# Gated cross-attention and experts: raw rows into the score matmuls with a centred Wq, and the router's logits from x.R and V.R

## The edit

The rows x are transposed as they come. What the norm did is put elsewhere: the mean is taken out of Wq and of R (each column minus its mean over the 512 inputs), and the scores are scaled by 1/std when the bias is added, tile by tile. The centred R stands as 8 more columns beside A (so 85 columns a score matmul), which gives x.R. The logits of ln(x1) are then (x.R + (exponents.(V.R)) / sum) times 1/std of x1; V.R is made once, from V transposed. The second row transpose, its copies, the router's matmuls over xn2 and the transposes of the logits go; xn2 is still made and stored. The biases bq and bk are loaded as columns.

```diff
-                for n, v in enumerate((bq, bk, bv)):
-                    sp.dma_start(bias_s[:, n, :], row(v)).then_inc(small_in, 16)
+                sp.dma_start(bkT[:, :], column(bk), allow_slow_non_contiguous=True).then_inc(bias_in, 16)
+                sp.dma_start(bqT[:, :], column(bq), allow_slow_non_contiguous=True).then_inc(bias_in, 16)
...
+                def second_norm(g):
+
+                    n, tiles = g % 2, slice(g * GT, all_of(g))
+                    spread(g, mv2, mv2_done, veps2, veps2_done, rstd2, rstd2_done)
...
+                    pool.wait_ge(routes_added, g + 1)
+                    pool.tensor_tensor(logits[:, tiles, :], logits[:, tiles, :],
+                                       rstd2[n][:, :].unsqueeze(2).to_broadcast([P, GT, E]), ALU.mult)\
+                        .then_inc(logits_scaled, 1)
...
+                def bias_and_max(g):
...
+                    for j in range(GT):
+                        nc.vector.scalar_tensor_tensor(biased[n][:, j, :], sc[n][:, j, 0:KV], rstd[n][:, j:j + 1],
+                                                       bqK[:, keys], ALU.mult, ALU.add).then_inc(bias_added, 1)
+                    dve.wait_ge(bias_added, all_of(g))
+                    nc.vector.tensor_reduce(negmax[n][:, :], biased[n][:, :, :], AX.X, ALU.max, negate=True)\
+                      .then_inc(negmax_done, 1)
+
+                def routes(g):
...
+                    dve.wait_ge(routes_done, all_of(g))
+                    nc.vector.tensor_tensor(routed[n][:, :, :], rt, rsum[n][:, :].unsqueeze(2).to_broadcast([P, GT, E]),
+                                            ALU.mult).then_inc(routes_weighed, 1)
+                    dve.wait_ge(routes_weighed, g + 1)
+                    nc.vector.tensor_tensor(logits[:, tiles, :], sc[n][:, :, KV:KR], routed[n][:, :, :], ALU.add)\
+                      .then_inc(routes_added, 1)
...
+                        d = i - WQ_T
+                        nc.vector.tensor_reduce(wq_sum[:, d:d + 1], bank(i, H), AX.X, ALU.add).then_inc(centred_dve, 1)
+                        dve.wait_ge(centred_dve, d // 2 + 1)
+                        nc.vector.scalar_tensor_tensor(WqT[:, d, :], wq_sum[:, d:d + 1].to_broadcast([P, H]), -1.0 / H,
+                                                       bank(i, H), ALU.mult, ALU.add).then_inc(copied_dve, 1)
...
+                for s in range(1, NG + 1):
+                    if s < NG:
+                        bias_and_max(s)
+                    if s + 1 < NG:
+                        first_statistics(s + 1)
+                    routes(s - 1)
+                    residual(s - 1)
+                    dve.wait_ge(x1_done, all_of(s - 1))
+                    statistics(s - 1, x1[(s - 1) % 2], stats2, stats2_done, mv2, mv2_done)
...
+                for s in range(1, NG + 1):
+                    act.wait_ge(ex_transposed, all_of(s - 1))
+                    nc.scalar.activation(exT[:, :, :], ep[0:KV, :, :], ACT.Copy).then_inc(exT_ready, 1)
+                    if s + 1 < NG:
+                        rows_out(s + 1)
                     if s < NG:
+                        exponents(s)
+                    if s >= 2:
+                        normalise(s - 2)
+                normalise(NG - 1)
...
+                def rows_in(g):
+
+                    pe.wait_ge(x_in[g % XS], 16 * (g // XS + 1))
+                    for j in range(GT):
+                        if g or j >= 2:
+                            pe.wait_ge(xT_ready, g * GT + j - 1)
+                        for k in range(HC):
+                            last = nc.tensor.transpose(tp[j % 2][:, k, :], xg[g % XS][:, j, k * P:(k + 1) * P], ident[:, :])
+                        last.then_inc(x_transposed, 1)
+
+                def scores(g):
...
+                        for k in range(HC):
+                            last = nc.tensor.matmul(sc[g % 2][:, j, 0:KR], xT[:, j, k, :], AR[:, k, batch_of(g), :],
+                                                    start=(k == 0), stop=(k == HC - 1))
...
+                def attend(g):
+
+                    pe.wait_ge(exT_ready, g + 1)
+                    if g >= 1:
+                        pe.wait_ge(routes_added, g)
+                    for j in range(GT):
+                        nc.tensor.matmul(rt[:, j, :], exT[:, j, :], VR[:, batch_of(g), :], start=True, stop=True)\
+                          .then_inc(routes_done, 1)
+                    for j in range(GT):
+                        if g or j >= 2:
+
+                            pe.wait_ge(x1_done, g * GT + j - 1)
+                        nc.tensor.matmul(op[j % 2][:, :], exT[:, j, :], V_s[:, batch_of(g), :], start=True, stop=True)\
+                          .then_inc(attn_done, 1)
...
                 for s in range(1, NG + 1):
                     if s < NG:
...
-                        for k in range(HC):
-                            last = nc.tensor.matmul(ep[0:E, :, :], R_s[:, k, :], xn2T[:, :, k, :],
-                                                    start=(k == 0), stop=(k == HC - 1))
-                        last.then_inc(logitsT_done, 1)
+                        scores(s)
+                    exponents_in(s - 1)
+                    if s + 1 < NG:
+                        rows_in(s + 1)
+                    if s == 1:
+                        for b in range(B):
+                            copied(V_R + b)
+                    attend(s - 1)
```

More of the change, by code:

```diff
@@ L249, in flamingo_layer @@
             WqT = sb("WqT", [P, HC, H])
+            wq_sum, wq_mean = sb("wq_sum", [P, HC]), sb("wq_mean", [P, HC])
             R_s = sb("R_s", [P, HC, E])
+            R_c = sb("R_c", [P, HC, E])
             ctx_s = sb("ctx_s", [KV, B, H])
@@ L291, in flamingo_layer @@
             block = ctx.enter_context(nc.Block())
-            STEPS = NG + 4
-            CTX_T, BQ_T, K_T = 0, B, B + 1
+            CTX_T, K_T = 0, B
             WQ_T = K_T + HC
             BQ_K = WQ_T + HC
-            A_ = BQ_K + 1
+            R_T = BQ_K + 1
+            A_ = R_T + 1
             V_ = A_ + HC
+            V_T = V_ + B
+            V_R = V_T + B
             ring = [op[0], op[1], sc[0].rearrange("p a n -> p (a n)"), sc[1].rearrange("p a n -> p (a n)")]
             def bank(i, cols, rows=P):
-                return ring[i % 4][0:rows, 0:cols]
+                return (ring[i % 4] if i < V_ else op[i % 2])[0:rows, 0:cols]
@@ L324, in _ @@
                 sp.dma_start(g_s[:, 0:1], row(g_xattn).to_broadcast([P, 1])).then_inc(g_in, 16)
                 sp.dma_start(g_s[:, 1:2], row(g_ffn).to_broadcast([P, 1])).then_inc(g_in, 16)
-                sp.dma_start(Wq_s[:, :, :], Wq.rearrange("(k p) n -> p k n", p=P)).then_inc(q_in, 16)
+                sp.dma_start(R_s[:, :, :], router.rearrange("(k p) n -> p k n", p=P)).then_inc(router_in, 16)
+                sp.dma_start(bv_s[:, :], row(bv)).then_inc(bv_in, 16)
                 sp.dma_start(xg[0][:, :, :], x_v[:, 0:GT, :]).then_inc(x_in[0], 16)
@@ L371, in norm @@
[L371 to L377, removed]
+                def second_norm(g):
+                    n, tiles = g % 2, slice(g * GT, all_of(g))
+                    spread(g, mv2, mv2_done, veps2, veps2_done, rstd2, rstd2_done)
+                    pool.tensor_scalar(negmean2[n][:, :], mv2[n][:, :, 0], -1.0, None, ALU.mult).then_inc(shift2_done, 1)
+                    pool.wait_ge(rstd2_done, g + 1)
+                    pool.wait_ge(shift2_done, 2 * g + 1)
+                    pool.tensor_tensor(shift2[n][:, :], negmean2[n][:, :], rstd2[n][:, :], ALU.mult).then_inc(shift2_done, 1)
+                    pool.wait_ge(routes_added, g + 1)
+                    pool.tensor_tensor(logits[:, tiles, :], logits[:, tiles, :],
+                                       rstd2[n][:, :].unsqueeze(2).to_broadcast([P, GT, E]), ALU.mult)\
+                        .then_inc(logits_scaled, 1)
@@ L379, in _ @@
+                for g in range(2):
+                    spread(g, mv, mv_done, veps, veps_done, rstd, rstd_done)
+                for s in range(1, NG + 1):
+                    if s + 1 < NG:
+                        spread(s + 1, mv, mv_done, veps, veps_done, rstd, rstd_done)
+                    second_norm(s - 1)
             @block.vector
             def _(dve):
-                def copy_out(i, dst, src):
-                    dve.wait_ge(made, i + 1)
-                    nc.vector.tensor_copy(dst, src).then_inc(copied_dve, 1)
@@ L391, in statistics, with first_statistics @@
                         nc.vector.bn_aggr(mv[n][:, j, :], stats[n][:, j, :]).then_inc(mv_done, 1)
-                def residual(g):
-                    n = g % 2
+                def first_statistics(g):
+                    dve.wait_ge(x_in[g % XS], 16 * (g // XS + 1))
+                    statistics(g, xg[g % XS], stats, stats_done, mv, mv_done)
+                def bias_and_max(g):
+                    n, keys = g % 2, slice(batch_of(g) * KV, (batch_of(g) + 1) * KV)
+                    dve.wait_ge(rstd_done, g + 1)
```

(204 more changed lines are left out.)

189 lines of the change are left out of this document (51 added, 138 removed).

## The computation

```python
Q, K, V = ln(x) @ Wq + bq, ctx @ Wk + bk, ctx @ Wv + bv
attn = softmax(Q @ K.T) / sqrt(512)
x = x + tanh(g_xattn) * (attn @ V)
h = ln(x)
probs = softmax(h @ router)                 # 8 experts, top 2, capacity 1280
# each expert takes its heaviest rows: down(silu(h @ gate) * (h @ up)) * weight, added back
x = x + tanh(g_ffn) * experts(h, probs)
```

## The kernel as it stood

| what | value |
|---|---|
| time, median of 3 | 2550.99 us (2549.54 to 2551.36) |
| the profiled execution | 2535.14 us, span 2533.4 us |
| busy over the span | PE 2441.4, DVE 1359.2, ACT 824.6, POOL 299.4 us |
| 110 to 130 us, busy | PE 19.10, DVE 11.59, ACT 15.85, POOL 3.39 us |
| 0 to 25 us | PE busy 17.20 us, DMA engines 85% busy |
| 165 to 235 us, choice of experts | PE busy 31.48 us, granted clock 0.64 |
| issue of the load of R (512 short pieces) | 2.81 us |
| first operation after the first stage | at 180.37 us |

### One profiled run, no edit

The page is one execution under the profiler, slowest core; times in us unless marked ns, Lnnn a source line. Parts: engine busy times, 40 slices in busy tenths (PEclk is TensorE's granted clock), DMA queues, the critical chain, the costliest instruction groups (busy, mean ns, idle before and its releaser), DMA issues.

```text
span 2533.4 us, 36138 instructions
## 1 busy us (share of the span) xinstructions
PE 2441.4 (96%) x12166; PEld 2063.0 (81%) x12167; DVE 1359.2 (54%) x2280; ACT 824.6 (33%) x1431; POOL 299.4 (12%) x382
## 2 busy tenths in 40 slices
PE   8975999999999999999999999999999999999996
PEld 6634888888888788888888989888888788888885
DVE  3645554555555655555455444455666555555554
ACT  3754222232223333332223222233333332333332
POOL 0213000020001200030001200003000300030002
PEclk9995999999999999999999999999999999999998
DMA  4532221142112422141212411114221512142223
GB/s 175 204 142 79 63 62 33 54 96 63 57 59 59 100 62 62 47 100 46 62 49 50 106 35 53 53 40 111 62 62 50 104 53 60 50 105 62 62 62 42
DMA packets 121728, 183.46 MB, mean 72 GB/s; under 512 B 7374, under 2 KB 73934, under 8 KB 121579
## 3 DMA queue, kind: packets, MB, share of 16 engines
q1 hardware_dynamic: 101643, 133.52, 16.8%
q0 software_dynamic: 20000, 48.77, 9.9%
HBM read 144.52 MB, written 40.37 MB: 73 GB/s over the span
## 4 chain that ended last, share of the span: by engine, by line
PE 87%; issue 1%; DVE 1%; ACT 1%; POOL 1%; DMA 0%; DVEq 0%; ACTq 0%; POOLq 0%
PE py L1286 10%; PE py L1288 10%; PE py L1287 10%; PE pg L1286 9%; PE pg L1287 9%; PE pg L1288 9%; PE pu L1287 9%; PE pu L1288 9%; PE pu L1286 9%; PE px L1279 2%; PE table_bank L157 1%; POOL out_dram L1113 0%; DVE hfull L1199 0%; DMA y<-xn_rows,gather_row 0%; DVE xT_rs L1191 0%
## 5 line engine op out<-in xcount | busy, mean ns | idle before, releaser
L1145 ACT ACTIVATE h_hd<-hfull 128x512 fp32r<-128x512 f32 (+1 forms) x384 | 215.3, 561 | 1109.6 <-DVE hfull L1199 1109.6
L1254 DVE TENSOR_TENSOR y<-py,y 128x512 f32<-128x512 f32 x560 | 379.4, 690 | 329.7 <-PE py L1288 325.6
L1199 DVE TENSOR_TENSOR hfull<-silu,pu 128x512 f32<-128x512 f32 (+1 forms) x384 | 228.3, 595 | 448.5 <-PE pu L1288 432.1
L1286 PE MATMUL pg<-xT_hd,wg_hd 128*128 128x512 f32 (+7 forms) x1220 | 447.7, 367 | 10.4 <-issue 6.4
L1287 PE MATMUL pg<-xT_rs,wg_hd 128*128 128x512 f32 (+7 forms) x1220 | 438.9, 360 | 0.0
L1288 PE MATMUL pg<-xT_hd,wg_rs 128*128 128x512 f32 (+7 forms) x1220 | 438.8, 360 | 0.0
L1287 PE MATMUL pu<-xT_rs,wu_hd 128*128 128x512 f32 (+7 forms) x1220 | 436.5, 358 | 0.0
L1288 PE MATMUL pu<-xT_hd,wu_rs 128*128 128x512 f32 (+7 forms) x1220 | 436.4, 358 | 0.0
L1286 PE MATMUL pu<-xT_hd,wu_hd 128*128 128x512 f32 (+7 forms) x1220 | 436.4, 358 | 0.0
L1286 PE MATMUL py<-wd_hd,h_hd 128*128 128x512 f32 x1088 | 431.3, 396 | 0.0
L1288 PE MATMUL py<-wd_hd,h_rs 128*128 128x512 f32 x1088 | 424.8, 390 | 0.0
(11 more groups left out here) (218 smaller groups left out, 2052.3 us busy)
## 6 DMA issues: line engine op xcount, KB each, us to landing
w_raw<-in_L_ffn_gate_w_dram SPq DMA_DIRECT2D x65, 512.0 KB, 3.6
w_raw<-in_L_ffn_up_w_dram SPq DMA_DIRECT2D x65, 512.0 KB, 3.5
w_raw<-in_L_ffn_down_w_dram SPq DMA_DIRECT2D x65, 512.0 KB, 3.7
xg<-in_x_dram SPq DMA_DIRECT2D x8, 1024.0 KB, 10.6
out_dram<-x SPq DMA_DIRECT2D x8, 1024.0 KB, 5.4
xn_rows<-xn SPq DMA_DIRECT2D x8, 1024.0 KB, 4.4
out_dram<-in_x_dram SPq DMA_DIRECT2D x1, 2560.0 KB, 17.3
xrow<-xn_rows,gather_now POOLq DMA_INDIRECT x96, 3.7
```

The lines of the kernel that those rows point to most:

```text
L1145: nc.scalar.activation(h_hd[:, it, bass.ds(c0, width)], hfull[:, 0:width], ACT.Copy)\
L1199: nc.vector.tensor_tensor(hfull[:, 0:width], silu[:, 0:width], pu[q % 2][:, 0:width], ALU.mult).then_inc(hfull_done, 1)
L1254: nc.vector.tensor_tensor(y[:, t, :], py[t % 2][:, :], y[:, t, :], ALU.add)\
L1286: nc.tensor.matmul(dst, lhd, rhd, start=(n == 0), stop=False)
```

## Measured

Faster: a run takes 1.2% less time than it did.

The changed kernel took 2512.38 us (median of four runs, 2512.15 to 2514.07) beside 2550.26 us for the kernel before (four runs, 2536.89 to 2551.36). The recorded ratio is 0.9877, 95% interval 0.9847 to 0.9907 (the two medians alone give 0.9851). The wide interval is the kernel before: its four runs differ by 14.5 us. A second comparison, in which the changed kernel was run again, gave 2512.58 us against 2546.12 us, ratio 0.9880 (0.9840 to 0.9919).

What follows compares the result with a forecast made beforehand. TensorE was taken as the bound, in the experts after the first 180 us and in the first stage's steady groups. Groups -20, start +4 and end -6 us sum to -22 us, giving 2529 us, range 2517 to 2541.

Steps and rivals of the forecast that it cites:

- The gain per group: First stage's steady groups: step from 16.1 to about 12 us, about 4 us for each of five groups, 20 us.
- VectorE's 12.3 us: Steady group: residuals 3.0 us, statistics 5.7, bias and maximum about 1.4, routes 0.5, with one wait for the scores.
- The start: Start of the first stage: new work costs about 8 us, bias matmuls left out of K give back 4.
- The 4 us given back: Start of the first stage: what leaving the bias matmuls out of K saves, 4 us.
- The end: Behind the last group: only the last store's landing, 5 to 6 us, follows it; 6 us gained.
- The risk named: Bias column loads, 512 four-byte pieces each, hold the queue ahead of Wq and x over 25 us: 2556 us; slower: 0.02.
- the sum: Whole kernel: -20 us for the groups, +4 for the start, -6 for the end: -22 us, 2529 us.

## Afterwards

### Why the prediction was right in direction and too small

**The main cause.** The first stage became 38.4 us shorter. Of this, 26.3 us in the steps from group to group and 6.0 behind the last group came because the router's own path (transpose the normalised rows again, multiply them with R, transpose the logits back) left TensorE, which sets the pace there; the other 6.0 us came from the start. With that path put back as idle work beside the new one, a group took 16.73 us instead of 10.96, the stretch behind the last group 20.1 us instead of 14.1, and the kernel 2547.7 us instead of 2512.4, the same as before the change (ratio 1.0012, 0.9988 to 1.0035). That the totals agree so closely is in part chance, since that run also had 5.7 us more in its start, where the granted clock read 0.58 for a stretch.

**Where the bound lies.** The prediction put it on TensorE in the first stage and left the experts' code out. That was right: four normalising passes a group put back on ScalarE as idle work (2.8 us) left the step at 10.96 us, while the second row transposes put back on TensorE (0.44 us a tile) made it 12.60. Whether the row transposes' wait for normalised rows, which the change also removed, held anything back was not tested.

**The gain per group was mis-sized.** The prediction took 5.3 us off TensorE's sequence and put 1.0 on, about 12 us, then let VectorE's 12.3 us set the step, and counted 4 us for each of five groups: 20 us. Measured: the router's path costs 5.77 us (1.64 for the transposes, 4.13 for the product and the way back), the products with V.R about 0.8 us, the step is 10.96 us and the seven intervals give 26.3 us. VectorE's work in a step is 10.17 us; the forecast of 12.3 was 10.6 us of work and 1.7 of waiting, where the steady step leaves 0.8 us of waits in all. Only four of the seven intervals took 16.1 us before (the others 11.1, 13.1 and 11.5); three of these gained 5.1 us each and the fourth 6.5; the second and the last of the seven gained 2.1 and 2.2, and the first 0.1.

**The start was the step that failed.** The prediction said that the start loses 8 us to the centring, V's transposes, V.R and an earlier row transpose, and gets 4 back for the bias matmuls left out of K: 4 us later. The first group's output came 6.0 us earlier, at 54.25 instead of 60.26 us. The price of the new work was not far off: from the first scores to the first output store it is 29.4 - 25.0 = 4.4 us, and ahead of the first scores TensorE spends 0.8 us on the sums of R's columns and waits 0.46 us for the centred Wq and 0.61 us for the copy of A, together about 6.3 us, an estimate. The 4 us given back were mis-sized: the first scores began at 24.89 instead of 35.26 us, 10.4 us earlier in spite of that work, so about 12 us came back, by the same estimate. Most of it is the rate of TensorE. The bias matmuls of K use one row of the array, and while they are mixed in, the K products run at half speed: eight passes took 2.42 us each time with one-row matmuls put back as idle work, and 1.21 us by the third product when the same idle matmuls used all rows. Between these two versions, one run each, the first scores moved by 6.9 us. TensorE also began at 4.38 instead of 7.55 us, since it no longer waits for the bias rows; what that alone is worth no run shows.

**The end was right.** 6 us forecast, 6.0 measured (20.1 to 14.1 us from the last output store to the end of the stage), for the reason given: only the store of the normalised rows is left behind them. With the second transposes alone put back the stretch stayed at 14.0 us, so it was the product with R and the way back that had held the stage.

**The loads of the biases as columns.** The risk named, that these two loads of 4-byte pieces hold the queue for 25 us, did not come: their issues took 0.50 and 0.51 us, and they landed in 5.6 and 5.9 us.

**What the sum left out.** It took every microsecond saved in the stage as saved in the end. The medians moved by 37.9 and 33.5 us in the two comparisons, for 38.4 us of stage, so most of it did arrive. Over all runs, 24 of the kernel before and eight of the changed one, the medians are 2544.5 and 2512.4 us, 32.1 apart: about 6 us are lost. The two profiled executions lie 21.1 us apart and so lose 17.3, but the one of the kernel before was 9.4 us faster than its median. The loss of these two lies at the changes of expert, where TensorE waits ahead of the first gate and up matmuls (21.8 us in the profile after, 8.8 in the one before, most of it with nothing in the profile that it waited for), and where the granted clock read 0.66 behind the wait that was looked at. The Trainium skill, Runtime: NRT & Kernel Launch, Instruction fetch mechanics, says that a taken branch to code outside the window held ready forces a fetch before execution goes on. The traces agree in the place: the long waits stand at the branches into an expert's code or close behind them. That they are fetches was not tested. What makes the waits 8.8 us in one profile and 21.8 in another, and spreads the times of the kernel before over 22 us, stays open.

### What to carry to other kernels

A matmul with a small result is not a cheap one: the router's product, 8 x 512 numbers, took 3.6 us a group. Its passes of 512 columns took 593 ns each, nearly the 607 ns of the passes of 512 columns that make the attention's result. And 8 more columns on the score matmuls cost nothing (32 passes start to next start 3.53 us with 77 and with 85 columns). At the start of a kernel, add a bias in the copy out of PSUM, TensorE's result memory, and not by a one-row matmul: here the work around such matmuls ran at half speed. When a stage ahead of branching code is shortened, compare the stage's end in both traces as well as the total, because the waits at the branches can differ by more than a small gain (here 8.8 to 21.8 us), and take the median of many runs, since one profiled execution can lie 9 us off it.

### What the runs showed of the hardware that was not expected

- In these starts the rate of TensorE rose later where one-row matmuls were mixed in. The kernel before, busy from 7.55 us on and with the last one-row matmul at 22.68, first ran fast at about 28 us; without them, the changed kernel was fast by about 11 us, with its K products beginning at 7.54. The granted clock's column reads 1.00 in both starts, so there the durations had to be read. The Trainium skill, TensorE: Matmul & The Clock Gate, Part 1: The HAM clock gate, says that the array starts at half its clock and is released by activity. The traces agree with the halving: eight passes in 2.42 and later 1.21 us. In the run with one-row matmuls put back as idle work the K products stayed at 2.42 us for as long as these were mixed in.
- A wait of 4.27 us at a change of expert was followed by matmuls at 0.43 us spacing instead of 0.23 for about 6 us, with the stretch's granted clock at 0.66. The wait cost about 3 us more than itself, an estimate from fourteen matmuls that each began some 0.2 us later after the one before.
- With idle matmuls over all rows put into the start, the granted clock read 0.65 from 44 to 50 us, just behind sixteen passes of 8 columns for V.R (the second line below), and the 32 score passes took 5.44 us instead of 3.78. It was so too with one-row matmuls put in (6.15 us) and with the router's path put back (6.65 us). In the changed kernel and in the two other variants the same sixteen passes were followed by 3.78 us; what decides was not tested.

```profile
40.00:44.00 4.00, 3.28 (x37) 2.82 (x35) 0.71 (x2) 2.66 (x6) 0.00 (x0) 1.00 0.02 4
44.00:50.00 6.00, 6.00 (x37) 6.00 (x37) 0.69 (x4) 0.00 (x0) 0.00 (x0) 0.65 0.00 0
```
